# Spreading the table look-ups of later tiles over the first tile's groups in a pairwise-interaction tower

### What is the reference?

```python
# 40 fields, 32 wide; batch 2048; twelve tables have 1000 or 1250 rows
e = jnp.stack([tbl_f[ids[:, f]] for f in range(40)], axis=1)
vi, vj = e[:, I, :], e[:, J, :]                 # all 780 pairs i < j
z = jnp.einsum('bke,kef,bkf->bk', vi, W, vj)    # W: 780 x 32 x 32
h = jnp.concatenate([z, dense_ctx], axis=1)
h = jnp.maximum(h @ W_top1 + b_top1, 0.0)       # 796 -> 512
h = jnp.maximum(h @ W_top2 + b_top2, 0.0)       # 512 -> 256
y = h @ W_top3                                  # 256 -> 1
```

### What was edited?

The plan begins with the look-ups of tile 0. Then come, in one sequence of 62 groups, the hot groups of all tiles and tile 0's other groups. The look-ups of tiles 1 to 3 stand between them by a table of counts, and so do the turns of tile 0's gathered chunks. The ids of one chunk go to one of four slots (before: two buffers of three chunks). There are five one-hot slots instead of four. The row numbers stand in front of the first table's half and come with the same load. The first splits are put in another order, and the last split of chunks 1 and 2 is taken apart from the one before it. The z of even tiles moves out of the space shared with the tables.

```diff
-ONEHOT_SLOTS = 4
+ONEHOT_SLOTS = 5
+IDS_SLOTS = 4
+ROW_NUMBERS = 16
...
-    open_groups = []
-    for n in range(TILES):
-        for c in range(HOT):
-            plan.extend(("hot", n, c, k) for k in range(ROW_BLOCKS[c]))
-            if open_groups:
-                group(*open_groups.pop(0))
-            open_groups += [(n, of) for of in HOT_GROUPS if of[0] == c]
-    for x, of in enumerate(open_groups):
-        if x == 1:
-            plan.append(("turn", 0, HOT, 0))
-        group(*of)
-
-    for n in range(TILES):
+    plan.extend(("hot", 0, c, k) for c in range(HOT) for k in range(ROW_BLOCKS[c]))
+    steps = beside_first_tile()
+    for k, (n, of) in enumerate(first_tile()):
+        group(n, of)
+        plan.extend(steps[k])
+    for n in range(1, TILES):
...
+def first_tile():
+    hot = [[(n, of) for of in HOT_GROUPS] for n in range(TILES)]
+    blocks = [[(0, of) for of in COLD_GROUPS if of[2][0] == b] for b in range(1, Z_BLOCKS)]
+    return hot[0] + hot[1] + blocks[0] + blocks[1] + blocks[2] + blocks[3] + hot[2] + blocks[4] + blocks[5] + hot[3]
+
+LOOK_UPS = {(1, 0): (0, (7, 1)), (1, 1): (1, (6, 2)), (1, 2): (2, (4, 6)),
+            (2, 0): (4, (2, 2, 2, 1, 1)), (2, 1): (10, (2, 2, 2, 2)), (2, 2): (15, (2, 2, 2, 2, 2)),
+            (3, 0): (21, (2, 2, 2, 1, 1)), (3, 1): (27, (2, 1, 1, 1, 1, 1, 1)),
+            (3, 2): (35, (1, 1, 1, 1, 1, 1, 1, 1, 1, 1))}
+FIRST_TURN_AT = {3: (0, 3), 9: (0, 4), 14: (0, 5), 20: (0, 6), 26: (0, 7), 34: (0, 8), 45: (0, 9), 58: (1, 3)}
+
+def beside_first_tile():
+    steps = [[] for _ in first_tile()]
+    for (n, c), (first, counts) in LOOK_UPS.items():
+        done = 0
+        for k, many in enumerate(counts):
+            steps[first + k] += [("hot", n, c, done + x) for x in range(many)]
+            done += many
+    for k, (n, c) in FIRST_TURN_AT.items():
+        steps[k].append(("turn", n, c, 0))
+    return steps
...
-        row_number = sb("row_number", [P, max(ROW_BLOCKS)])
+        z_even = sb("z_even", [P, COLD_BLOCKS, TB])
...
+            numbers_raw = early.enter_context(
+                nc.sbuf_tensor("numbers_raw", [P, ROW_NUMBERS + BLOCKS_BEFORE[HOT] * P], FP32))
+            row_number = numbers_raw[:, 0:ROW_NUMBERS]
...
             def load_ids16(n, c):
-                fields = slice(c * PER, (c + 1) * PER)
-                sp.dma_start(ids16[n % 2][:, fields, :],
-                             x["hot_ids"][fields, n * TB:(n + 1) * TB].partition_broadcast(P),
-                             ).then_inc(ids16_loaded[n % 2][c], 16)
+                u = n * HOT + c
+                sp.dma_start(ids16[:, u % IDS_SLOTS, :, :],
+                             x["hot_ids"][c * PER:(c + 1) * PER, n * TB:(n + 1) * TB].partition_broadcast(P),
+                             ).then_inc(ids16_loaded[u % IDS_SLOTS], 16)
...
-            for c in range(HOT):
-                load_ids16(1, c)
+            load_ids16(1, 0)
...
-            for n in range(2, TILES):
-                for c in range(HOT):
-                    sp.wait_ge(onehot_made, HOT_STEP[n - 2, c, ROW_BLOCKS[c] - 1] + 1)
-                    load_ids16(n, c)
+            for u in range(IDS_SLOTS, TILES * HOT):
+                n, c = divmod(u - IDS_SLOTS, HOT)
+                sp.wait_ge(onehot_made, HOT_STEP[n, c, ROW_BLOCKS[c] - 1] + 1)
+                load_ids16(*divmod(u, HOT))
...
-            for half in range(2):
-                act.dma_start(raw[:, FIRST[half]].rearrange("p k s d -> p (k s d)"),
-                              x["hot"][:, FIRST[half].start * P:FIRST[half].stop * P]).then_inc(first_loaded[half], 16)
-            act.dma_start(row_number[:, :], x["rows"]).then_inc(numbers_loaded, 16)
+            middle, last = (ROW_NUMBERS + half.stop * P for half in FIRST)
+            act.dma_start(numbers_raw[:, 0:middle], x["hot"][:, 0:middle]).then_inc(first_loaded[0], 16)
+            act.dma_start(numbers_raw[:, middle:last], x["hot"][:, middle:last]).then_inc(first_loaded[1], 16)
...
             split_hi(FIRST[0], first_loaded[0])
+            split_mid(FIRST[0], 0)
             split_hi(FIRST[1], first_loaded[1])
-            split_mid(FIRST[0], 0)
...
-            dve.wait_ge(numbers_loaded, 16)
+            split_rest(FIRST[0], 0)
+            dve.wait_ge(first_loaded[0], 16)
             compare(0)
-            split_rest(FIRST[0], 0)
+            split_lo(FIRST[0], 0)
             compare(1)
-            split_lo(FIRST[0], 0)
+            compare(2)
             split_rest(FIRST[1], 1)
-            compare(2)
+            compare(3)
             split_lo(FIRST[1], 1)
...
-                        if HOT_STEPS[j][0] == 0 and HOT_STEPS[j][1] > 0 and HOT_STEPS[j][2] == 0:
-                            split_rest(blocks_of(HOT_STEPS[j][1]), HOT_STEPS[j][1] + 1)
-                            split_lo(blocks_of(HOT_STEPS[j][1]), HOT_STEPS[j][1] + 1)
+                        tile, chunk, row_block = HOT_STEPS[j]
+                        if tile == 0 and chunk > 0 and row_block == 0:
+                            split_rest(blocks_of(chunk), chunk + 1)
+                        if tile == 0 and chunk > 0 and row_block == 2:
+                            split_lo(blocks_of(chunk), chunk + 1)
                         compare(j)
```

More of the change, by code:

```diff
@@ L138, in steps_of @@
         steps[NEXT_TURN_AT].append(("turn", n + 1, HOT, 0))
[L139 to L147, removed]
+    for m, first in enumerate(HID1_FROM):
+        for t in range(Z_BLOCKS):
+            steps[first + t].append(("hid1", n - 1, m, t))
+    for m, first in enumerate(HID2_FROM):
+        for t in range(HID1 // P):
+            steps[first + t].append(("hid2", n - 1, m, t))
+    for t in range(HID2 // P):
+        steps[OUT_FROM + t].append(("out", n - 1, 0, t))
     return steps
@@ L194, in constants @@
         pick_dense[d, d // PER, PER * DENSE_SLOT + d % PER] = 1.0
-    rows = (np.arange(P)[:, None] + P * np.arange(max(ROW_BLOCKS))[None, :]).astype(np.float32)
-    return {"ident": np.eye(P, dtype=np.float32), "pick": pick, "pick_dense": pick_dense, "rows": rows}
+    return {"ident": np.eye(P, dtype=np.float32), "pick": pick, "pick_dense": pick_dense}
 def lay_out(inputs):
@@ L225, in lay_out @@
     dense[:DENSE] = np.asarray(inputs["dense_ctx"]).T
+    numbers = (np.arange(P)[:, None] + P * np.arange(ROW_NUMBERS)[None, :]).astype(np.float32)
     out = {"ids": ids, "hot_ids": np.ascontiguousarray(ids[:, list(HOT_FIELDS)].T.astype(np.int16)),
-           "hot": hot.reshape(P, -1), "pairs": w, "dense": dense, "w1": w1,
+           "hot": np.concatenate([numbers, hot.reshape(P, -1)], axis=1), "pairs": w, "dense": dense, "w1": w1,
            "w2": np.ascontiguousarray(np.asarray(inputs["W_top2"]).reshape(-1, P, HID2).transpose(1, 0, 2)),
@@ L268, in dlrm_tower_kernel @@
         with ExitStack() as early:
-            raw = early.enter_context(nc.sbuf_tensor("raw", [P, BLOCKS_BEFORE[HOT], PER, DIM], FP32))
-            ids16 = [early.enter_context(nc.sbuf_tensor(f"ids16_{x}", [P, HOT * PER, TB], INT16)) for x in range(2)]
+            numbers_raw = early.enter_context(
+                nc.sbuf_tensor("numbers_raw", [P, ROW_NUMBERS + BLOCKS_BEFORE[HOT] * P], FP32))
+            row_number = numbers_raw[:, 0:ROW_NUMBERS]
+            raw = numbers_raw[:, ROW_NUMBERS:].rearrange("p (k s d) -> p k s d", s=PER, d=DIM)
+            ids16 = early.enter_context(nc.sbuf_tensor("ids16", [P, IDS_SLOTS, PER, TB], INT16))
             piece = early.enter_context(nc.sbuf_tensor("piece", [P, PIECES, BLOCKS_BEFORE[HOT], PER, DIM], BF16))
@@ L275, in dlrm_tower_kernel @@
         w2 = sb("w2", [P, HID1 // P, HID2])
-        z = sb("z", [P, 2, COLD_BLOCKS, TB])
+        z_odd = sb("z_odd", [P, COLD_BLOCKS, TB])
         h1 = sb("h1", [P, HID1 // P, TB])
@@ L287, in dlrm_tower_kernel @@
         raw_loaded = {c: sem(f"raw_loaded{c}") for c in range(1, HOT)}
-        ids16_loaded = [[sem(f"ids16_loaded{n}_{c}") for c in range(HOT)] for n in range(2)]
-        numbers_loaded = sem("numbers_loaded")
+        ids16_loaded = [sem(f"ids16_loaded{x}") for x in range(IDS_SLOTS)]
         pick_loaded = sem("pick_loaded")
@@ L332, in z_place, with groups_to @@
         def z_place(n, b):
-            return z_hot[:, n, :] if b == 0 else z[:, n % 2, b - 1, :]
-        def groups_before(n):
-            return TILES * NH + n * NC
+            return z_hot[:, n, :] if b == 0 else (z_odd if n % 2 else z_even)[:, b - 1, :]
+        def groups_to(n):
+            return max(g for g, (tile, (c, _, _)) in enumerate(GROUPS) if tile == n and c >= HOT) + 1
         def last_bank(x):
@@ L344, in load_ids16, with load_raw @@
             def load_ids16(n, c):
-                fields = slice(c * PER, (c + 1) * PER)
-                sp.dma_start(ids16[n % 2][:, fields, :],
-                             x["hot_ids"][fields, n * TB:(n + 1) * TB].partition_broadcast(P),
-                             ).then_inc(ids16_loaded[n % 2][c], 16)
+                u = n * HOT + c
```

(20 more changed lines are left out.)

### What does the profiler show before the change?

One profiled execution on the slowest core, in us unless ns is written; L12 is line 12 of the kernel. 1 busy time (PEld: TensorE's weight loads), 2 busy tenths in 40 slices (PEclk: granted clock), 3 DMA queues, 4 the chain that ended last, 5 costly groups with the idle time before them and its releaser, 6 DMA issues.

```text
span 679.5 us, 13941 instructions
## 1 busy us (share of the span) xinstructions
PE 652.8 (96%) x6232; PEld 187.1 (28%) x6232; DVE 533.0 (78%) x512; ACT 67.3 (10%) x105; POOL 433.2 (64%) x456
## 2 busy tenths in 40 slices
PE   1699999999999999999999999999999999999998
PEld 0233343222222222222222222222222222222243
DVE  3888998899999987788788787887887878787700
ACT  2200101010000010011011110110011100110101
POOL 5777777777777777777777777777777777000000
PEclk9999999999999999999999999999999999999999
DMA  8964112301010111101101101110110111000000
GB/s 226 293 144 81 29 14 42 126 15 15 14 15 14 15 16 14 15 14 15 15 14 15 15 15 15 14 15 14 15 15 14 15 14 15 1 1 1 1 1 0
DMA packets 24052, 22.72 MB, mean 33 GB/s; under 512 B 8308, under 2 KB 22356, under 8 KB 23832
## 3 DMA queue, kind: packets, MB, share of 16 engines
q0 software_dynamic: 14528, 7.70, 8.3%
q1 hardware_dynamic: 9032, 13.60, 7.0%
q10 hardware_dynamic: 432, 0.53, 0.3%
HBM read 21.78 MB, written 0.01 MB: 32 GB/s over the span
## 4 chain that ended last, share of the span: by engine, by line
PE 86%; DVE 10%; issue 2%; DMA 1%; ACT 1%; DVEq 0%; ACTq 0%
PE z_ps L598 27%; PE t_ps L571 27%; PE aux_ps L619 11%; DVE prod L511 6%; PE aux_ps L548 6%; PE t_ps L576 5%; PE t_ps L631 4%; DVE onehot L497 3%; PE aux_ps L626 3%; PE aux_ps L611 2%; DMA row_number<-const_rows 1%; PE t_ps L635 1%; PE aux_ps L639 1%; PE z_ps L593 1%; ACT piece L419 0%
## 5 line engine op out<-in xcount | busy, mean ns | idle before, releaser
L401 POOL DMA_INDIRECT rows<-in_tbl,ids_all x448 | 429.8, 959 | 141.8 <-issue 135.9
L511 DVE TENSOR_TENSOR prod<-t_ps,et_odd 128x1024 f32<-128x1024 f32 x180 | 208.7, 1201 | 51.7 <-PE t_ps L571 43.5
L511 DVE TENSOR_TENSOR prod<-t_ps,et_even 128x1024 f32<-128x1024 f32 x180 | 206.9, 1200 | 32.4 <-PE t_ps L571 26.3
L598 PE MATMUL z_ps<-prod,pick_sb 128*32 128x512 f32 x1560 | 213.1, 604 | 1.6 <-DVE prod L511 1.1
L571 PE MATMUL t_ps<-et_hot,w 32*128 32x512 f32 x704 | 105.8, 640 | 0.0
L548 PE MATMUL aux_ps<-onehot,piece 128*32 128x512 bf16 x1176 | 77.2, 397 | 22.8 <-DVE piece L487 13.7
L619 PE MATMUL aux_ps<-z,w 128*32 128x512 f32 x576 | 82.5, 592 | 0.0
L497 DVE TENSOR_SCALAR onehot<-ids,row_number 128x2048 bf16<-128x2048 int16 (+1 forms) x104 | 68.3, 719 | 12.8 <-DMA row_number<-const_rows 10.8
L598 PEld LDWEIGHTS z_ps<-prod,pick_sb 128*32 128x32 f32 x1560 | 31.6, 108 | 159.4 <-DVE prod L511 145.3
L511 DVE TENSOR_TENSOR prod<-t_ps,et_hot 128x1024 f32<-128x1024 f32 (+1 forms) x40 | 42.6, 1112 | 11.0 <-PE t_ps L571 5.4
L548 PEld LDWEIGHTS aux_ps<-onehot,piece 128*32 128x32 bf16 x1176 | 31.8, 100 | 68.5 <-DVE piece L487 21.1
(11 more groups left out here) (38 smaller groups left out, 188.6 us busy)
## 6 DMA issues: line engine op xcount, KB each, us to landing
rows<-in_tbl,ids_all POOLq DMA_INDIRECT x448, 2.4
ids<-in_hot_ids SPq DMA_DIRECT2D x12, 512.0 KB, 11.2
w<-in_w SPq DMA_DIRECT2D x1, 1792.0 KB
w<-in_pairs SPq DMA_DIRECT2D x2, 576.0 KB, 11.0
w<-in_pairs SPq DMA_DIRECT2D x2, 448.0 KB, 11.1
raw<-in_hot SPq DMA_DIRECT2D x1, 640.0 KB, 13.9
w<-in_pairs SPq DMA_DIRECT2D x2, 320.0 KB, 12.3
raw<-in_hot ACTq DMA_DIRECT2D x2, 256.0 KB, 5.0
```

What stands on the lines that cost most here:

```text
L401: nc.gpsimd.indirect_dma_start(rows[:, q % ROW_SLOTS, b, s * DIM:(s + 1) * DIM], None, x[f"tbl_{field}"], bass.IndirectOffsetOnAxis(ap=ids ...
L511: nc.vector.tensor_tensor(prod[:, g % PROD_SLOTS, 2 * half:2 * half + size, :], ps[:, 0:size, :], et(n, right).unsqueeze(1).to_broadcast([ ...
L598: last = nc.tensor.matmul(z_ps[col * DIM:(col + 1) * DIM, :], pick[:, slot, :], prod[:, g % PROD_SLOTS, u, :], start=(block_ > 0 and g == ...
```

### What were the times without the change?

| | |
|---|---|
| time, median of 3 | 681.6 us |
| profiled execution | 681.26 us, span 679.5 us |
| TensorE matmul busy | 652.8 us (96%) |
| VectorE busy | 533.0 us (78%) |
| GpSimd busy | 433.2 us (64%) |
| ScalarE busy | 67.3 us (10%) |
| comparisons on VectorE (L497) | 104, 68.3 us |
| products on VectorE (L511) | 400, 458.2 us |
| first products of tile 1 (into `prod` from `et_odd`) | at 246.7 us |

### Faster or slower?

The kernel now needs 1.5% less time.

The kernel after takes 671.86 us (670.27 to 672.51, four runs), before 681.65 us; the ratio is 0.9853 with a 95% interval of 0.9836 to 0.987. It is 9.8 us faster. The prediction of 671 us (664 to 678) held. The profiled execution after took 671.89 us, with a span of 670.1 us (before 679.5).

What follows compares the result with a forecast made beforehand. VectorE was taken to bound the kernel up to tile 1's first products at 246.7 us, TensorE behind. Idle time removed, 2.5 + 2 + 4 + 2 = 10.5 us, from 681.65 us gave 671 us, between 664 and 678.

Steps and rivals of the forecast that it cites:

- the start: Up to 40 us: row numbers loaded with the table's first half, 2.5 us earlier; VectorE idles 2 us less from 10 us.
- the join: Where the two phases meet, 100 to 140 us: VectorE's idle time falls to the last stretch's 6%, 4 us saved.
- elsewhere: The remaining stretches before tile 1's first products at 246.7 us: 2 us of VectorE's idle time saved.
- the spreading: Look-ups spread over tile 0's groups, expected to cut VectorE's uneven idle time, most at 100 to 140 us (4 us).
- The gathers: GpSimd's 448 gathers limit the gain: tile 3's second group needs the 24th chunk; gain beyond 17 us lost there.
- The way to the other side: Look-ups fill TensorE's slack, both engines wait in turn; 5% more idle on 214.5 us gives about 683 us; slower: 0.05.

### Why was the prediction right, and where its terms were off?

The prediction was a gain of 10.5 us, all of it idle time of VectorE in front of tile 1's first products: 4.5 us at the start, 4 us at the join (the stretch from 100 to 140 us, where the look-ups of the kernel before end) and 2 us elsewhere. The time was right, 671.86 us against 671, and so was the mechanism: up to tile 1's first products VectorE has the same work (214.5 us before, 214.1 us after), and its idle time from 5 us on fell from 27.2 to 14.9 us. The tiles behind kept their time where nothing waited for gathers (397.7 us before, 397.8 us in the old order with the other edits, from tile 1's first products to the last copy of tile 3's sums). That the forecast came within 1 us is partly luck: tile 1 started 12.7 us earlier, which is more than the sum, and 3.4 us of it were lost in tile 3, where the prediction lost nothing. That VectorE and not TensorE sets the pace is argued from its idle time, not shown by a run of its own: from 140 us to tile 1's first products TensorE is shown busier (93.67 of 94 us, VectorE 87.72), and no run made one of the two engines alone faster.

The main cause of the measured gain is a faster start together with either of two edits that stand in for each other: the fifth one-hot slot, or the spreading that the change is named for. The start (row numbers in the table's load, the new order of the splits, the id slots) makes tile 1's first products 4.8 us earlier (246.7 to 241.9 us). With it in place, in the old order of the plan (all look-ups first) and in the spread one:

| order of the plan, one-hot slots | tile 1's first products | time |
|---|---|---|
| old, four | 241.9 us | 676.11 us |
| old, five | 236.7 us | 671.19 us |
| spread, four | 235.8 us | 671.25 us |
| spread, five (the kernel after) | 234.0 us | 671.86 us |

Either edit takes 4.9 us off the time, and the second brings nothing more: it gains 1.8 or 2.7 us by tile 1, and the wait for gathers in tile 3 takes that back.

- **The start, foreseen as 2.5 us from the row numbers and 2 us from the splits: right.** Row numbers alone brought tile 1's start from 246.7 to 244.5 us and the time to 679.66 us; with the splits and the id slots, still in the old order with four one-hot slots, tile 1 started at 241.9 us. That is 4.8 us.
- **The spreading, foreseen as 4 us at the join and 2 us elsewhere: right in sum without the fifth slot, mis-sized in its parts.** With four slots it made tile 1's start 6.1 us earlier (241.9 to 235.8 us). VectorE's busy time from 100 to 140 us rose by 6.1 us (33.3 to 39.4 us), more than the 4 us foreseen, but from 40 to 100 us it fell by 1.9 us (56.5 to 54.6 us). There tile 1's look-ups and the first turn of gathered rows stand right behind each other: in the kernel after VectorE is idle for 3.2 us from 50 to 70 us, and with each of these look-ups whole behind one group 1.8 us. The two misses nearly cancel. On top of the fifth slot the spreading moved tile 1's start by 2.7 us only (236.7 to 234.0 us).
- **The fifth one-hot slot: no term of the sum.** The prediction did not name it. In the old order it took the time from 676.11 to 671.19 us, because TensorE no longer runs out of one-hots while VectorE makes products (the waits of its look-ups for them from 40 to 100 us fell from 12.6 to 4.0 us), and put alone into the kernel before it gave 678.27 us. In the spread order it is worth 1.8 us at tile 1's start and nothing in time.
- **The gathers (GpSimd's loads of single rows), foreseen to bite beyond a gain of 17 us: the place was right, the margin mis-sized.** They bit at a gain of 12.7 us, at the place that was named, the 24th gathered chunk, turned at tile 3's second group: TensorE waited 2.2 us for them and then ran partly at half clock, and tiles 1 to 3 took 401.1 instead of 397.7 us. The margin was that of the kernel before: there the last gather of this chunk starts at 495.2 us and its turn at 515.3 us, and rows land 2.4 us after the issue, which leaves 17.6 us. In the kernel after this gather starts at 501.8 us, so that 6.5 us of the margin were gone. What the prediction left out is that it moves the comparisons: spread out, they overlap 80 gathers instead of 65 and lengthen them by 13.2 instead of 6.6 us in all. That the end hangs on the gathers is shown twice: with the gathers' first ids loaded first the kernel took 667.88 us, and with eight more gathers 682.47 us, 10.6 us more, though tile 1 started at the same time.
- **The way to the other side**, both engines full and waiting for each other with 5% more idle time, did not come: VectorE was busy 214.1 of the 229 us from 5 to 234 us.

So in the kernel after the spreading shows nothing on top of the fifth slot: it gains 2.7 us by tile 1, and the later gathers take 3.4 us. With the ids of the first gathers loaded first it is worth about 4 us (667.88 us, against 671.68 us with the old order and the same ids), and with tile 1's look-ups each whole behind one group besides, the kernel takes 666.52 us.

### What carries over to other kernels?

When two engines hand blocks to each other and one of them has other work in between, count how many blocks lie ready while it is away: here one more slot brought as much as a new order of the work, 4.9 us each, and the two together brought no more. A gain in an early stage moves the deadline of every stream that runs beside it, so work out its slack with durations from the new arrangement, not the old one. And when several edits come together, take out the headline edit first, and then each of the others: two edits may bring the same gain, and taking out one of them alone makes it look worthless.

### What did the runs show of the hardware?

A comparison and a gather that overlap slow each other, and it matters how they meet. A gather that begins 0.18 us into a comparison, with 0.56 us of it left, takes 1.37 instead of 0.94 us; one that begins 0.21 us before a comparison's end takes 1.02 us; a comparison that begins 0.6 us into a gather takes 0.87 instead of 0.74 us. Beside runs of eight comparisons the gathers fall into step, one to every two comparisons (1.33 us), and take 1.02 us. The Trainium skill, page "SBUF — State Buffer", section "Who interferes with whom", says that VectorE's `tensor_scalar` can enter a mode that uses both of its ports, that it then holds the pair that GpSimd needs to write its descriptors, and that the second to come blocks fully. These rows agree with that: what the gather loses is what is left of the comparison, less about 0.13 us. That this port is the cause was not tried here.

After a gap of about 2 us in which TensorE waited for gathers, its matmuls ran at a mean granted clock of 0.67 from 506 to 510 us and a set of eight sums took 1.94 instead of 1.07 us, so that a wait shown as 2.2 us cost 3.4 us. With eight more gathers, where the longest wait was 5.8 us, the mean granted clock was 0.60 from 515 to 520 us.
